# TensorE skips the bank wait at units that GpSimd drives, and token norms end in halves

### What is the reference?

```python
x = x + L0_conv(_gn(x))      # 3x3 convolution, then a selective scan in 4 directions, 16 states
x = x + L1_conv(_gn(x))      # a recurrence of 16 steps
t = _to_tokens(x)
t = t + L2_attn(_ln_t(t))    # linear attention; its output is normed as well
t = t + L2_ffn(_ln_t(t))     # 8 experts, the best 2 of each token
t = t + L3_attn(_ln_t(t))    # 4 layers of linear attention, 8 heads
t = t + L3_ffn(_ln_t(t))     # spectral filters: 16 filters over the sequence

def selective_scan(...):     # inside L0_conv
    def step(h, inp):
        d_t, x_t, B_t, C_t = inp
        dA = jnp.exp(d_t[..., None] * As)
        h = dA * h + (d_t * x_t)[..., None] * B_t[:, :, None, :]
        y = jnp.einsum('bkdn,bkn->bkd', h, C_t)

def _ln_t(v, eps=1e-05):     # over the 64 channels of a token
    m = jnp.mean(v, axis=-1, keepdims=True)
    s = jnp.var(v, axis=-1, keepdims=True)
    return (v - m) / jnp.sqrt(s + eps)
```

### What was edited?

At an "a" slot TensorE no longer waits until the bank pair of that slot is free. The last operation of a token norm is made in two halves, each with a signal, and the turns (at the fourth norm also the products before them) wait for one half each. At the fifth norm the high and low parts are made by halves too. Three `keep_busy` get one product more.

```diff
@@ norm_dve
-            dve.tensor_tensor(units(dst), units(ln_c), over(st_rstd, C), MUL).then_inc(sig("normed"), 1)
+            for h in range(2):
+                own = slice(h * UN // 2, (h + 1) * UN // 2)
+                dve.tensor_tensor(units(dst)[:, own, :], units(ln_c)[:, own, :], over(st_rstd[:, own], C),
+                                  MUL).then_inc(sig("normed"), 1)
@@ scalar, fifth norm
-            act.wait_ge(sig("normed"), 5)
-            act.activation(xn_hl[:, 0, :], xn, ACT.Copy).then_inc(sig("xn_high"), 1)
+            for h in range(2):
+                act.wait_ge(sig("normed"), 9 + h)
+                act.activation(half(xn_hl[:, 0, :], h), half(xn, h), ACT.Copy).then_inc(sig("xn_high"), 1)
@@ vector
-            dve.wait_ge(sig("normed"), 2)
+            dve.wait_ge(sig("normed"), 4)
...
-            dve.wait_ge(sig("xn_high"), 1)
-            dve.tensor_tensor(xn_hl[:, 1, :], xn, xn_hl[:, 0, :].bitcast(F32), SUB).then_inc(sig("xn_low"), 1)
+            for h in range(2):
+                dve.wait_ge(sig("xn_high"), h + 1)
+                dve.tensor_tensor(half(xn_hl[:, 1, :], h), half(xn, h), half(xn_hl[:, 0, :], h).bitcast(F32),
+                                  SUB).then_inc(sig("xn_low"), 1)
@@ tensor, scan stage
-                slot_free(at)
+                if kind != "a":
+                    slot_free(at)
@@ tensor, token layers
-            def turn(src, bank):
+            def turn(src, bank, normed=0):
 
                 for j in range(TILES):
+                    if j % 4 == 0:
+                        wait(pe, sig("normed"), normed and normed - 1 + j // 4)
                     mm = pe.transpose(ps[:, bank + j // 4, (j % 4) * P:(j % 4 + 1) * P], src(j), ident)
...
-            keep_busy(4, 5)
-            pe.wait_ge(sig("normed"), 1)
-            turn(tile(xn), 0)
+            keep_busy(4, 6)
+            turn(tile(xn), 0, 2)
...
-            keep_busy(0, 13)
-            pe.wait_ge(sig("normed"), 3)
-            turn(tile(xn), 0)
+            keep_busy(0, 14)
+            turn(tile(xn), 0, 6)
...
-            keep_busy(3, 7)
-            pe.wait_ge(sig("normed"), 4)
+            keep_busy(3, 8)
             for j in range(TILES):
+                if j % 4 == 0:
+                    pe.wait_ge(sig("normed"), 7 + j // 4)
                 mm = pe.matmul(ps[:, 2, 0:P], tile(xn)(j), tile(xn)(j), start=(j == 0), stop=(j == TILES - 1))
...
             keep_busy(6, 7)
-            pe.wait_ge(sig("normed"), 5)
-            turn(tile(xn), 0)
-            pe.wait_ge(sig("xn_low"), 1)
+            turn(tile(xn), 0, 10)
+            pe.wait_ge(sig("xn_low"), 2)
```

### What does the profiler show before the change?

The page is one execution under the profiler, slowest core; times in us unless marked ns, Lnnn a source line. Parts: engine busy times, 40 slices in busy tenths (PEclk is TensorE's granted clock), DMA queues, the critical chain, the costliest instruction groups (busy, mean ns, idle before and its releaser), DMA issues.

```text
span 805.1 us, 7056 instructions
## 1 busy us (share of the span) xinstructions
PE 714.7 (89%) x2456; PEld 358.1 (44%) x2456; DVE 605.0 (75%) x588; ACT 350.2 (43%) x386; POOL 413.5 (51%) x229
## 2 busy tenths in 40 slices
PE   5979989989989899998988877888897889999997
PEld 4633333333333333332333222355435567777775
DVE  5599999999999999999999959636793444333432
ACT  4576475455844655556444236132103233223331
POOL 4066998999989989899889900000051000000000
PEclk9979999999999999999999988998899989999999
DMA  5144564665645745545465360300730000000000
GB/s 165 48 143 137 184 235 148 221 203 175 201 152 180 227 151 197 189 148 208 145 234 184 132 274 14 113 1 1 274 144 1 0 1 1 1 0 0 0 0 27
DMA packets 30126, 97.76 MB, mean 121 GB/s; under 512 B 4132, under 2 KB 4870, under 8 KB 29358
## 3 DMA queue, kind: packets, MB, share of 16 engines
q1 hardware_dynamic: 30096, 97.38, 35.6%
HBM read 95.78 MB, written 1.59 MB: 121 GB/s over the span
## 4 chain that ended last, share of the span: by engine, by line
PE 40%; DVE 33%; issue 12%; POOL 7%; ACT 5%; DMA 3%; DVEq 0%; SPq 0%; POOLq 0%; ACTq 0%
PE ps L1726 14%; DVE area L1162 11%; DVE ps L1150 6%; PE ps L1462 6%; POOL area L608 4%; PE ps L1439 4%; PE ps L1742 4%; DVE area L354 3%; DMA area<-c_rows 3%; DVE area L1158 3%; PE ps L1430 1%; DVE small L426 1%; PE ps L1383 1%; ACT area L800 1%; POOL area L624 1%
## 5 line engine op out<-in xcount | busy, mean ns | idle before, releaser
L608 POOL TENSOR_TENSOR area<-area 128x1024 f32<-128x1024 f32 x127 | 297.9, 2370 | 32.4 <-DVE area L1162 24.8
L1462 PE MATMUL ps<-area,cst 128*128 128x512 f32 x512 | 254.5, 622 | 10.0 <-POOL area L608 4.8
L1162 DVE TENSOR_TENSOR_SCAN area<-area,ps 128x1024 f32<-128x1024 f32 x111 | 249.8, 2274 | 4.1 <-ACT area L800 0.9
L800 ACT ACTIVATE area<-area,floors,par_sb 128x1024 f32<-128x1024 f32 x111 | 132.8, 1233 | 62.1 <-DVE area L1162 55.6
L1462 PEld LDWEIGHTS ps<-area,cst 128*128 128x128 f32 x512 | 89.0, 191 | 123.9 <-issue 92.1
L1150 DVE TENSOR_TENSOR ps<-ps,area 128x1024 f32<-128x1024 f32 x111 | 132.9, 1212 | 10.0 <-PE ps L1430 9.9
L1726 PE MATMUL ps<-stack,sel 128*128 128x512 f32 (+1 forms) x576 | 116.9, 364 | 0.8 <-DVE sel L1346 0.8
L1726 PEld LDWEIGHTS ps<-stack,sel 128*128 128x128 f32 x576 | 97.7, 192 | 20.1 <-DVE sel L1346 1.2
L455 DVE COPY area<-ps 64x1024 f32<-64x1024 f32 x32 | 39.2, 1227 | 74.3 <-PE ps L1742 41.4
L705 POOL COPY area<-area 128x256 f32 (+1 forms) x16 | 6.4, 401 | 133.0 <-PE ps L1742 133.0
L453 ACT ACTIVATE area<-ps 64x1024 f32<-64x1024 f32 x32 | 32.6, 1020 | 96.5 <-PE ps L1726 53.7
(11 more groups left out here) (300 smaller groups left out, 713.6 us busy)
## 6 DMA issues: line engine op xcount, KB each, us to landing
area<-c_rows SPq DMA_DIRECT2D x145, 512.0 KB, 4.4
area<-phi_scaled SPq DMA_DIRECT2D x1, 4104.0 KB, 24.8
area<-in_m_phi_dram SPq DMA_DIRECT2D x4, 1024.0 KB, 8.1
area<-phi_scaled SPq DMA_DIRECT2D x1, 4096.0 KB, 14.4
area<-in_q_t_dram SPq DMA_DIRECT2D x1, 1024.0 KB, 13.7
c_rows<-tok SPq DMA_DIRECT2D x28, 32.0 KB, 2.8
area<-in_dft_dram SPq DMA_DIRECT2D x1, 784.0 KB
area<-in_m_u_dram SPq DMA_DIRECT2D x1, 768.0 KB, 6.1
```

What stands on the lines that cost most here:

```text
L608: pool.tensor_tensor(scan_order(prod[:, u % PRODS, :], k), lines(state[:, u % STATES, :], k), lines(c_sb[:, u % COPIES, :], k), MUL).then_ ...
L800: act.activation(dst, delta[:, n % 2, :], ACT.Exp, bias=floors[:, k, i:i + 1], scale=par_sb[:, k, i:i + 1]).then_inc(sig("decayed"), 1)
L1162: dve.tensor_tensor_scan(state[:, u % STATES, :], decay[:, u % DECAYS, :], drive_pair(u), 0.0, MUL, ADD).then_inc(sig("scanned"), 1)
L1462: mm = pe.matmul(ps[:, 6 + h, :], con("center"), half(prod[:, u % PRODS, :], h), start=(u % (UNITS // 2) == 0), stop=(u % (UNITS // 2) == ...
```

### How long did it take before?

| | before |
|---|---|
| the profiled execution | 806.93 us |
| its span | 805.1 us |
| granted clock of TensorE, mean | 0.965 |
| TensorE (PE) busy | 714.7 us (89%) |
| VectorE (DVE) busy | 605.0 us (75%) |
| GpSimd (POOL) busy | 413.5 us (51%) |
| ScalarE (ACT) busy | 350.2 us (43%) |
| scans L1162, 111 of them | 249.8 us |
| sums L1462, 512 products | 254.5 us |
| weighing L608, 127 of them | 297.9 us |
| filters L1726, 576 products | 116.9 us |
| first and last start of the scans L1162 | 39.9 and 457.6 us |

### What was expected?

VectorE was taken to bound the scan stage, and its last operation to be on the path at a norm. Scan waits 5 us plus norms 2.5 us made 7.5 us, giving 797.5 us, range 791.5 to 803 us.

### Faster or slower?

The kernel after the change takes 793.06 us, the median of six runs (789.41 to 794.42); the kernel before, run beside it, took 804.53 us (six runs, 798.88 to 806.16). The change made the kernel faster by 11.5 us. It is faster by over 1%, which had a chance of 0.43; within 1% had 0.54.

A forecast was written before the change was run, and what follows sets the result against it.

The forecast's parts named there:

- VectorE sets the pace of the scan stage, and six of its ten waits go: Scan stage: VectorE is the bound; its six waits of 1.09 us after soft terms mostly go, four others stay.
- sized at 5 us: Scan stage: spread comes 0.74 to 1.0 us earlier, six times; 4.4 to 6 us gained, say 5.
- The other waits only move sums that nobody awaits: Scan stage, remaining GpSimd units: dropping the bank wait there only moves sums that nobody awaits; no gain counted.
- GpSimd might take some back: Scan stage: GpSimd, nearly as full as VectorE, could take back some of the 5 us.
- The norms, 2.5 us: Norms in halves: about 0.55 us at each of three, 1 us at the last, 0.1 us lost at norm two.
- One product more as a filler, priced at 0.45 us: Filler before a norm: it ends half a microsecond before the norm operation starts, so one product of 0.45 us more fits.
- The clock, for which nothing was counted: TensorE: its shorter idle may keep its clock up a little better; counted as nothing.
- The way to slower: Filter stage: granted clock falls for longer, 117 us of products stretch by a tenth, ending at 809 us; slower chance 0.03.

### Why was the prediction right on the side and too small?

The change took 11.5 us off, and 7.5 were forecast; the likeliest class was within 1%, and the measured gain is 1.3%. The main cause is the one that was named: TensorE no longer stands between the two halves of the soft terms, the sums that it does in the scan stage for the next block. With the wait dropped at those six slots alone the kernel took 793.5 us, with it dropped at the other eleven GpSimd units alone 804.6 us, against 805.0 us for the kernel before, run beside them. Of that gain some 6 us are VectorE's waits in the scan stage: the fastest executions with and without it, both at a mean granted clock of 0.982, took 792.67 and 798.72 us. The rest goes with TensorE's clock, by a way that is not shown. The range did not need the clock to hold: the parts that were forecast measure 8.7 us, which alone would give 795.8 us.

- **VectorE sets the pace of the scan stage, and six of its ten waits go.** Right. VectorE waited for TensorE's spreads ten times, 9.9 us in all, and waits four times, 3.4 us, after the change. From the fourth start of VectorE's scan from SBUF (50.85 us before, 50.65 after) to its last, 406.8 us became 400.7. In the traced runs of the whole change and of the dropped wait alone it all came through to the first norm. In two others with the wait dropped at the six slots (the whole change without the fillers, and the six slots alone) 3.3 and 1.9 us of it were lost again, with the granted clock at 0.78 to 0.87 in stretches of the scan stage.
- **It was sized at 5 us, and is 6.** The forecast gave the spread a head start of 0.74 to 1.0 us, and most of VectorE's 1.09 us for it. From the start of the first half to the second spread behind it, it was 10.41 us before (331.86 to 342.27) and is 9.40 after (327.65 to 337.05): 1.01 us, the upper end. The idle time that the trace shows between the halves is 0.74 us because products overlap in their ends; counted from start to start, eight products take 3.43 us (16 in a row span 7.13 us after the change, eight 3.70 before), and the second half began 4.44 us after the first.
- **The other waits only move sums that nobody awaits.** Right, shown by the run with these eleven alone, 804.6 us against 805.0, ratio 1.0011.
- **GpSimd might take some back.** It did not: with GpSimd busy for 413.6 us as before, VectorE's scans never waited for it in the traced run after the change.
- **The norms, 2.5 us.** Right. Beside a run that has the old norms and the same full clock from the first norm to the second (the one with fillers alone), the stretches from norm to norm are shorter by 0.53, 0.80 and 0.53 us, that behind the fifth by 0.88, and that behind the second longer by 0.07: 2.7 us. The halves and fillers alone brought the fastest run from 798.7 to 794.9 us. On top of the dropped wait the medians do not show it: the dropped wait alone took 794.0 us, with the halves too 794.0, with halves and fillers 793.1, and the intervals are too wide to tell 2.7 us from nothing.
- **One product more as a filler, priced at 0.45 us.** Misread: one product is two instructions, and the fillers before the first norm went from 4.46 us to 5.32. It fits all the same: they end at 518.79 us, and the first turn starts at 519.17.
- **The clock, for which nothing was counted.** This is the term that failed. The scan stage's 6 us and the norms' 2.7 make 8.7 of the 11.5 us between the medians, and the fastest executions, both at a mean granted clock of 0.982, are 9.3 us apart (798.7 and 789.4). So 2 to 3 us, an estimate by subtraction, are left for TensorE's clock being low less often. One place is seen in the traces, the first products of the filters: their stage took 156.3 us before and 154.1 after. It took 155.5 to 155.6 us, at a granted clock of 0.76 in its first 7 us, in five other runs, four of them with the fifth norm whole and one with it in halves; it took 154.0 in the run with halves and fillers alone, at full clock. With halves the clock is held up there in two of three traced runs, without in none of five: a sign that the halves do it, and no proof. Another place only looks like one: the eight product instructions behind the first norm took 5.34 us in the trace before and 3.67 after, but 3.67 in every other traced run too, that with the wait dropped at the other eleven units among them, whose median is that of before.
- **The way to slower was a longer fall of the clock in the filter stage.** It did not come: no traced run has that stage longer than the 156.3 us of before.

The mean granted clock goes with the time of a single execution: before, 798.7 us at 0.982 and 808.6 at 0.965; after, 789.4 at 0.982 and 794.4 at 0.973. The Trainium skill says of the clock gate ("TensorE: Matmul & The Clock Gate", Part 1) that its phase is not tied to the kernel's start, so that what one and the same kernel gets is "run-variable"; the 34 runs of the kernel before, 798.7 to 808.6 us, agree.

What stays open: why the dropped wait alone, which changes no instruction behind the scan stage, also makes the low clock rarer there. The eight runs of the two kernels with it (17 units, and six) lie between 792.7 and 796.1 us, where the 34 of the kernel before spread over 10 us. Neither the fillers nor the halves are needed for it, nor is the dropped wait: with halves and fillers alone the median fell by 7.1 us, of which the stretches from norm to norm account for 2.7. Alone the two parts took off 10.6 and 7.1 us, together 11.5, as if both held the same gain from the clock. A place where it can lie is the stretch from the first norm to the third: it took 46.70 us at a granted clock of 0.89 in the trace before (806.93 us), and 42.25 at 1.00 in that of the kernel with the wait dropped at the other eleven units (798.73 us). That any shift of the later stages would do the same is a rival that was not tried. What decides when the clock falls was not found.

### What carries over to other kernels?

Look for a wait that an engine does for a buffer that it will not write in this turn, and then for those among such waits that stand in the middle of a long run of work that a full engine awaits: here six of seventeen gave all that dropping the wait gave. Size such a wait from start to start of the instructions, not by the idle time that the profile shows between pipelined products. Where one operation ends a chain and the next engine works by tiles, halves with a signal each gave half a microsecond per place for 0.06 us of cost; and where executions spread over 1%, compare many runs, and fastest with fastest, before a gain of a few microseconds is explained by parts.

### What did the runs show of the hardware that was not expected?

Two halves of an operation on VectorE, issued one behind the other with no wait between, took 1.29 us together where the whole took 1.23, though each half is 0.69 us long: the second starts before the first has ended. On ScalarE two halves that each waited for VectorE spanned 1.23 us, the whole 1.06. The Trainium skill ("VectorE: DVE Perf Modes", the section on the TRN2 errata) says that operations from SBUF on these two engines pay a fixed cost for each instruction. On VectorE one instruction more cost 0.06 us here, when the two followed each other directly.

TensorE's clock fell or held at the same place in two executions whose instructions there are the same and wait alike: the eight product instructions behind the first norm took 5.34 us in the kernel before and 3.67 in the one with three fillers more, both after a wait of 0.34 us.
